# Routing weights, row numbers and running sums of a mixture-of-experts decoder on GpSimd instead of VectorE

## The chip, the cores and the metric

The kernel runs on one core of a Trainium2 chip. The metric is the device time of one execution in microseconds (us). Engines are named as the profile names them: PE is TensorE, DVE is VectorE, ACT is ScalarE, POOL is GpSimd, SP is the engine that issues most DMAs. Each engine works through its own instructions in order; between engines there are only semaphores.

## The reference

A decoder of three layers over 64 sequences of 64 tokens, 128 wide, 16 heads of 8: causal self-attention, cross-attention to a 96-wide context with a feed-forward part, and a layer with rotary attention whose feed-forward part is a mixture of experts. Only the last part is touched:

```
logits = xf @ w_router                        # 4096 tokens, 8 experts
probs = softmax(logits)
topw, topi = top_k(probs, 2)
topw = topw / sum(topw)
g = silu(einsum(xf, wg)); u = einsum(xf, wu)  # 8 experts, hidden 384
eo = einsum(g * u, wd)
out = sum over the two chosen experts of topw * eo
```

Of two chosen experts the weights depend on one number alone, the gap between the two logits: with w = e^gap (gap is negative or zero) the first weight is 1 / (1 + w) and the second w / (1 + w).

## The kernel before, in words

The 4096 tokens are cut into 8 tiles of 512; a tile lies in SBUF as 128 partitions by 4 sub-tiles by 128. Each tile goes through three kinds of job: SELF, CROSS and ROTARY attention. The 24 jobs are put in one order (`JOBS`), in which the kinds of different tiles alternate, and a job has four steps p = 0 to 3, each for a pair of sequences. In a step VectorE finds the maxima of the scores (`rmax`, L1444) and subtracts them (`shifted`, L1448), TensorE transposes them (L1231), ScalarE takes the exponential, TensorE multiplies by the values (L1247), VectorE divides (`rden`, `att`). Around this the table `STEPS` hangs named small steps of the jobs before and after; every engine walks the same table and does its own part of each name, so the table sets the order on each engine.

The names that matter here belong to the choice of experts of one tile, two jobs after its ROTARY job:

- `lg`: TensorE multiplies by the router; ScalarE copies the logits to SBUF.
- `c0` (`choose_dve`): VectorE takes the top values (`top`), the `gap`, marks which logits differ from the top ones (`other`, `keyed`).
- `c1` (`hot_dve`): VectorE makes two one-hot rows (`chosen`).
- `c2` (`carry_dve`): VectorE adds them (`sel`) and carries a running sum over the four sub-tiles (`carried`).
- `w1`: GpSimd raises e to the gap (`w1st`, L1669).
- `rk`: TensorE multiplies by a triangle of ones, which gives each token its rank within its expert (L1172, L1173); ScalarE copies `rank`. It waits for `sel_ready`, which c2 raises.
- `pl` (`place_dve`): VectorE turns rank and expert into the row where the token goes (`pos_i`), and puts the row numbers and both weights beside the tokens in `moved`.
- `m0` to `m7`: GpSimd issues eight indirect DMAs, which scatter the tile's tokens into `moved_dram`, sorted by expert (L1676).

For tiles 0 to 4 all of this lies inside the attention loop. For tiles 5, 6 and 7 it lies in the last stage, beside the experts' blocks: the list `TAIL_AT` says after which block each step comes (c2 and w1 of the three tiles after blocks 2, 9 and 15, their moves after blocks 6 to 13, 13 to 20 and 20 to 27). There are 71 blocks of 128 sorted tokens. For each, SP loads the rows, TensorE transposes them (L824), multiplies by the expert's gate and up weights (L834) and by its down weights (L842), VectorE forms the product and scales the result (L931, L936), and GpSimd scatters it to `y_dram` by an indirect DMA (L798). Blocks before FULL = 33 hold only tokens of tiles 0 to 4. Block 33 and later ones need the rows of all tiles:

```
            if j == FULL:
                store_pads()
                sp.wait_ge(experts_known, 2)
                for k in range(3):
                    sp.wait_ge(rows_moved[k], MOVED * BUFFER_OF.count(k))
```

While moves are being issued (blocks 6 to 28) the function `scattered` lets GpSimd scatter results only at half the rate of the blocks; after that it catches up.

GpSimd also makes the factors of the normalisations, in a helper `step` that waits for the step before, whatever it is, and, where `last` is given, waits for its own step and raises the semaphore with an instruction of its own (L1606 to L1614). These factors (`st`, `st2`), the sums of rotated keys and queries (L1684, L1686), and two copies of a normalised tile (`ap2`, L1661 and L1665) stand in the same queue as w1 and the moves.

Of the kernel before, what the change touches and what calls it, by code (L numbers as in the profile page):

```python
# [24 lines left out]
I32 = mybir.dt.int32  # L25
ALU = mybir.AluOpType
# [3 lines left out]
P = 128  # L30
# [332 lines left out]
def _build(nc, ctx, a, out):  # L363
# [24 lines left out]
    b2 = sb("b2", [P, E])  # L388

    w_exp = sb("w_exp", [P, EXPERTS, W_ALL])  # L390
    small = sb("small", [P, 20])

    fres = [sb(f"fres{r}", [P, SUB, E]) for r in range(4)]
    cin = [sb(f"cin{r}", [P, SUB, CE]) for r in range(2)]
# [123 lines left out]

    dve_chain = sem("dve_chain")
    sel_ready = sem("sel_ready")  # L520
    gap_ready = sem("gap_ready")
    weight_ready = sem("weight_ready")
    doubled = sem("doubled")
    rows_known = sem("rows_known")
# [39 lines left out]
    def choose_dve(dve, n):  # L564

        V, t, u = nc.vector, TILE_OF[n], used("lg", n)
        dve.wait_ge(ring_drained[u.bank], u.drained())
        for s in range(SUB):
            last = V.max(out=top[:, s, :], in_=logits[:, s, :])
        in_turn(dve, last)  # L570
        wait(dve, weight_ready, t)
        V.tensor_tensor(gap[:], top[:, :, 1], top[:, :, 0], ALU.subtract).then_inc(gap_ready, 1)
        for k in range(2):
            last = V.tensor_tensor(other[:, k], logits[:], per_expert(top[:, :, k]), ALU.not_equal)
        in_turn(dve, last)
        for k in range(2):
            last = V.scalar_tensor_tensor(keyed[:, k], other[:, k], float(EXPERTS), numbers, ALU.mult, ALU.add)
        in_turn(dve, last)

    def hot_dve(dve, n):  # L580

        V = nc.vector
        in_turn(dve, V.tensor_reduce(first_at[:, 0], keyed[:, 0], AX.X, ALU.min))
        in_turn(dve, V.tensor_tensor(chosen[:, 0], numbers, per_expert(first_at[:, 0]), ALU.is_equal))
        in_turn(dve, V.scalar_tensor_tensor(keyed[:, 1], chosen[:, 0], float(EXPERTS), keyed[:, 1], ALU.mult, ALU.add))
        in_turn(dve, V.tensor_reduce(first_at[:, 1], keyed[:, 1], AX.X, ALU.min))
        in_turn(dve, V.tensor_tensor(chosen[:, 1], numbers, per_expert(first_at[:, 1]), ALU.is_equal))

    def carry_dve(dve, n):

        V, t = nc.vector, TILE_OF[n]
        V.tensor_copy(carried[:, 0, :], region_at[:] if t == 0 else carried[:, SUB, :])
        in_turn(dve, V.tensor_tensor(sel[:], chosen[:, 0], chosen[:, 1], ALU.add))
        for s in range(SUB):
            add = V.tensor_tensor(carried[:, s + 1, :], carried[:, s, :], sel[:, s, :], ALU.add)
            if s < SUB - 1:
                in_turn(dve, add)
            else:
                add.then_inc(sel_ready, 1)

    def place_dve(dve, n):

        V, t, u = nc.vector, TILE_OF[n], used("rk", n)
        dve.wait_ge(ring_drained[u.bank], u.drained())
        in_turn(dve, V.tensor_tensor(at_expert[:], chosen[:], rank[:, 0:SUB, :].unsqueeze(1)
                                     .broadcast_to([P, 2, SUB, EXPERTS]), ALU.mult))
        in_turn(dve, V.reduce_sum(pos_f[:], at_expert[:], AX.X))
        r = BUFFER_OF[t]
        wait(dve, rows_moved[r], MOVED * EARLIER[t])
        V.tensor_copy(pos_i[r][:], pos_f[:])  # L610
        rows = const[:, C_ROW:C_ROW + 2 * SUBS].rearrange("p (k s) -> p k s", k=2)[:, :, t * SUB:(t + 1) * SUB]
        V.tensor_copy(moved[r][:].bitcast(I32)[:, :, :, E], rows)
        dve.wait_ge(weight_ready, t + 1)
        in_turn(dve, V.tensor_scalar(wsum[:], w1st[:], 1.0, None, ALU.add))
        in_turn(dve, V.reciprocal(moved[r][:, 0, :, E + 1], wsum[:]))
        V.tensor_tensor(moved[r][:, 1, :, E + 1], w1st[:], moved[r][:, 0, :, E + 1], ALU.mult).then_inc(rows_known, 1)

    def row_blocks(dve, out, add):

# [818 lines left out]
    def _(dve):  # L1438
# [43 lines left out]
        def cast_weights():  # L1482

            dve.wait_ge(weights_loaded, 16 * N_LOADS)
            V.tensor_copy(in_slots(w_xqk[:, 0, :]), by_slot(w_x[:, 0, :]))
            V.tensor_copy(in_slots(w_xqk[0:CE, 1, :]), by_slot(w_x[0:CE, 1, :]))
            V.tensor_copy(in_slots(ident_slots[:]), by_slot(ident))
            for k in range(2):
                V.tensor_scalar(in_slots(w_f[:, k, :]), by_slot(w_given_f[:, k, :]), cols[:, 5:6], None, ALU.mult)
            V.tensor_scalar(w_f[:, 2, :], w_f[:, 2, :], cols[:, 5:6], None, ALU.mult)  # L1490
            V.tensor_scalar(w_r[:], w_r[:], cols[:, 6:7], None, ALU.mult).then_inc(const_ready, 1)
            V.tensor_scalar(region_at[:], const[:, C_IOTA:C_IOTA + EXPERTS], float(REGION), None, ALU.mult)
            dve.wait_ge(pads_zero, 1)
            V.tensor_copy(pads.bitcast(I32)[:, :, E], const[:, C_PAD:C_PAD + EXPERTS + DUMMIES]).then_inc(pads_ready, 1)

# [20 lines left out]
        def use(name, n):  # L1516
            kind, t = KIND_OF[n], TILE_OF[n]
            if name == "st":
                if kind == SELF:
                    dve.wait_ge(x_loaded[t], 16)  # L1520
                else:
                    u = used("wo" if kind == CROSS else "ff", JOB_OF[t, kind - 1])
                    dve.wait_ge(ring_drained[u.bank], u.drained())
                stats_of(NORMS["st", n], xs[t])
            elif name == "ap" and n < 2:
                apply_first(n)
            elif name == "casts":
                cast_weights()
            elif name == "k0":
                first_out(name)  # L1530
            elif name == "st2":
                u = used("wo", n)
                dve.wait_ge(ring_drained[u.bank], u.drained())
                stats_of(NORMS["st2", n], hres)
            elif name == "c0":
                choose_dve(dve, n)
            elif name == "c1":
                hot_dve(dve, n)
            elif name == "c2":
                carry_dve(dve, n)  # L1540
            elif name == "pl":
                place_dve(dve, n)
            elif name in TABLES_A:
                table_a_dve(dve, name)
            elif name in TABLES_B:
                table_b_dve(dve, name)
            elif name in ("wo", "ff", "qr", "kr") or (kind == ROTARY and name in ("q", "k")):
                u = used(name, n)
                if name == "ff":
                    dve.wait_ge(b2_added, t + 1)  # L1550
                elif name == "wo" and kind == ROTARY:
                    wait(dve, base_ready, t)
                    dve.wait_ge(third_rows, t + 1)
                elif name in ("q", "qr"):
                    wait(dve, q_rotated, t)
                elif name in ("k", "kr"):
                    wait(dve, k_rotated, t)
                dve.wait_ge(ring_filled, u.filled())
                ps_g = ring[u.bank]
                drained = ring_drained[u.bank]  # L1560
                by_sub = ps_g[:].rearrange("p (s e) -> p s e", s=SUB)
                if name == "ff" or name == "wo" and kind == SELF:
                    V.tensor_tensor(xs[t], by_sub, xs[t], ALU.add).then_inc(drained, 1)  # L1563
                elif name == "wo":
                    V.tensor_tensor(hres[:], by_sub, fres[t % 4][:], ALU.add).then_inc(drained, 1)
                else:
                    k = ("q", "qr", "k", "kr").index(name)
                    V.tensor_tensor(by_seq(rope[:, k, :]), by_seq(ps_g[:]), table(C_SIN if k % 2 else C_COS), ALU.mult)\
                     .then_inc(drained, 1)
# [23 lines left out]
    @block.gpsimd  # L1593
    def _(pool):
        G = nc.gpsimd
        eps5, eps6, neg_half, zero, base_e = [small[:, SUB * k:SUB * k + SUB] for k in range(5)]
        G.memset(eps5, 1e-5)
        G.memset(eps6, 1e-6)
        G.memset(zero, 0.0)
# [50 lines left out]
        def use(name, n):  # L1650
# [9 lines left out]
            elif name == "ap2":  # L1660
# [3 lines left out]
                wait(pool, rows_moved[b], MOVED * EARLIER[t])  # L1664
                G.tensor_copy(moved[b][:, 1, :, 0:E], hn[b]).then_inc(doubled, 1)  # L1665
            elif name == "w1":
                wait(pool, rows_known, t)
                pool.wait_ge(gap_ready, t + 1)
                G.tensor_tensor(w1st[:], base_e, gap[:], ALU.pow).then_inc(weight_ready, 1)  # L1669
            elif name in MOVES:  # L1670
                b, (s, k) = BUFFER_OF[t], divmod(MOVES.index(name), 2)
                pool.wait_ge(rows_known, t + 1)
                pool.wait_ge(doubled, t + 1)
                if t in MOVE_SLOTS:
                    pool.wait_ge(scores_ready, PAIRS_BEFORE[name, t])
# [58 lines left out]
```

## Time and profile before

| what | before |
|---|---|
| median of 3 runs | 629.41 us (629.35 to 630.78) |
| the profiled execution | 625.43 us |
| its span, first to last instruction | 623.6 us |
| mean granted clock of TensorE in it | 0.985 of 2.4 GHz |
| attention loop, until the first block's transpose | 0 to 445.7 us |
| blocks and the final sum | 445.7 to 623.6 us |

The times of the runs and the profiled execution are different executions; the rows below all come from the profiled one. Its 625.43 us are the span and 1.8 us around it. In a list of instructions in order of time each row has the start, the length, the engine, the line, the operation and the tile written from the tiles read, and, in brackets, how long the engine stood idle before it and what ended that. In the chain of waits each row is a piece of the way that ended last: what was running, or what was waited for, at that time.

### The profile page before, as it was taken

To read this page: it belongs to the slowest core of one execution; us is meant where nothing else is said; L and a number is where in the kernel's file an instruction comes from. 1 tells how busy PE (TensorE), PEld (TensorE's weight loads), DVE (VectorE), ACT (ScalarE), POOL (GpSimd) and SP (SyncE) were. 2 spreads that over 40 slices of the span, in tenths; PEclk is the share of its full clock that TensorE was granted. 3 is DMA by queue.
4 is the path that set the end of the run, shared out by engine and by line. 5 is a ranking of instruction groups with operands and counts; after the bars stand their busy time and mean duration, and the time that the engine had idled before them with its cause. 6 is when DMAs were issued, how large, how long until landed. Compare 5 with 4: busy or idle time off the path is not lost.

```text
span 623.6 us, 28754 instructions
## 1 busy us (share of the span) xinstructions
PE 558.8 (90%) x11801; PEld 449.6 (72%) x11801; DVE 468.2 (75%) x1147; ACT 386.4 (62%) x805; POOL 259.8 (42%) x365
## 2 busy tenths in 40 slices
PE   4899999899999988999999899887799999999990
PEld 2677767667666766676667666665699999999980
DVE  5888888788878799888998989899565673433552
ACT  2766667566656675658676555643666666676650
POOL 5111111111211144445365564737257777744551
PEclk9999999999999999999999999998999999999996
DMA  6323222201000101010010010110132123432445
GB/s 160 98 87 100 72 73 70 84 19 34 21 7 29 37 4 33 29 49 31 6 59 26 28 38 15 38 33 29 50 82 80 57 87 87 112 95 79 131 141 172
DMA packets 45215, 38.64 MB, mean 62 GB/s; under 512 B 11504, under 2 KB 37808, under 8 KB 45088
## 3 DMA queue, kind: packets, MB, share of 16 engines
q1 hardware_dynamic: 36688, 23.96, 13.4%
q0 software_dynamic: 4320, 8.92, 4.4%
q10 hardware_dynamic: 4080, 3.93, 2.1%
q8 instruction: 96, 1.57, 1.0%
q14 instruction: 31, 0.25, 0.1%
HBM read 18.75 MB, written 12.01 MB: 49 GB/s over the span
## 4 chain that ended last, share of the span: by engine, by line
PE 60%; DVE 22%; issue 6%; POOL 5%; ACT 3%; DMA 3%; SPq 0%; POOLq 0%; DVEq 0%; ACTq 0%
PE ps_s L834 13%; PE ring L1231 8%; PE ring L1185 7%; DVE rmax L1444 7%; PE ring L842 6%; DVE shifted L1448 6%; PE ps_s L1219 5%; PE ring L1247 5%; PE ring L1072 3%; PE ps_s L1200 2%; PE ring L1164 2%; PE ring L1078 2%; DVE stats L1468 2%; POOL moved_dram L1676 2%; PE ring L1160 2%
## 5 line engine op out<-in xcount | busy, mean ns | idle before, releaser
L1278 ACT ACTIVATE probsT<-ring 128x512 f32<-128x512 f32 x192 | 104.5, 594 | 112.8 <-PE ring L1231 111.9
L1444 DVE TENSOR_REDUCE rmax<-ps_s 128x16 f32<-128x1024 f32 x96 | 117.1, 1220 | 15.8 <-PE ps_s L1219 14.6
L1448 DVE TENSOR_TENSOR shifted<-ps_s,rmax 128x1024 f32<-128x1024 f32 x96 | 117.6, 1225 | 10.2 <-PE ring L1072 0.5
L1231 PEld LDWEIGHTS ring<-const,shifted 128*128 128x128 f32 x768 | 83.7, 142 | 42.4 <-issue 40.6
L1231 PE MATMUL ring<-const,shifted 128*128 128x128 f32 x768 | 106.9, 282 | 4.5 <-DVE room L1563 2.1
L931 DVE TENSOR_TENSOR room<-room,ps_s 128x384 f32<-128x384 f32 x71 | 39.3, 554 | 75.6 <-PE ring L842 57.0
L1247 PEld LDWEIGHTS ring<-vbd,probsT 128*32 128x32 f32 x6144 | 63.1, 110 | 42.3 <-issue 25.6
L798 POOL DMA_INDIRECT y_dram<-room x71 | 70.2, 988 | 53.0 <-DVE room L936 40.2
L834 PE MATMUL ps_s<-room 128*128 128x128 f32 x648 | 81.5, 276 | 1.4 <-issue 0.7
L1247 PE MATMUL ring<-vbd,probsT 128*32 128x18 f32 x6144 | 72.3, 187 | 8.4 <-issue 5.9
L834 PEld LDWEIGHTS ps_s<-room 128*128 128x128 f32 x648 | 76.7, 192 | 2.2 <-issue 1.4
L1676 POOL DMA_INDIRECT moved_dram<-moved,pos_i x56 | 55.7, 994 | 46.9 <-PE ps_s L1219 24.4
L1609 POOL TENSOR_TENSOR pt<-mv,small 128x4 f32<-128x4 f32 x24 | 4.8, 200 | 164.4 <-DVE mv L1473 164.4
L1219 PE MATMUL ps_s<-room,qT 32*64 32x256 f32 x1536 | 63.8, 394 | 2.8 <-DVE shifted L1448 2.1
L842 PE MATMUL ring<-w_exp,room 128*128 x426 | 59.1, 275 | 0.5 <-DVE room L936 0.5
L875 ACT ACTIVATE room<-w_exp 128x768 f32 x54 | 45.4, 843 | 19.5 <-issue 19.0
L842 PEld LDWEIGHTS ring<-w_exp,room 128*128 128x128 f32 x426 | 53.2, 192 | 0.7 <-issue 0.7
L1349 ACT ACTIVATE vbd<-ring 64x256 f32<-64x256 f32 x96 | 38.2, 398 | 13.0 <-PE ring L1078 12.1
L1458 DVE RECIPROCAL rden<-ring 128x16 f32<-128x16 f32 x96 | 23.8, 248 | 16.3 <-PE ring L1247 15.7
L896 ACT ACTIVATE room<-ps_s 128x384 f32<-128x384 f32 x71 | 33.7, 474 | 2.9 <-PE ps_s L834 2.9
L1609 POOL TENSOR_TENSOR rstd<-pt,small 128x4 f32<-128x4 f32 x32 | 33.1, 1035 | 2.5
L1200 PE MATMUL ps_s<-maskb,identb 32*64 32x256 bf16 (+1 forms) x1024 | 24.1, 256 | 8.1 <-DVE shifted L1448 6.7
(199 smaller groups left out, 912.9 us busy)
## 6 DMA issues: line engine op xcount, KB each, us to landing
room<-kS SPq DMA_DIRECT2D x92, 64.0 KB
room<-moved_dram SPq DMA_DIRECT2D x71, 65.0 KB, 1.9
room<-y_dram ACTq DMA_DIRECT2D x10, 256.0 KB, 3.1
room<-in_x SPq DMA_DIRECT2D x8, 256.0 KB, 4.2
cin<-in_ctx SPq DMA_DIRECT2D x8, 192.0 KB, 2.8
w_exp<-in_L_ffn_wg SPq DMA_DIRECT2D x8, 192.0 KB, 3.0
w_exp<-in_L_ffn_wu SPq DMA_DIRECT2D x8, 192.0 KB, 3.1
w_exp<-in_L_ffn_wd SPq DMA_DIRECT2D x8, 192.0 KB, 3.5
```

Of the source, the lines that this page charges most:

```text
L798: G.indirect_dma_start(out=y_dram, in_=yb[r], in_offset=None, out_offset=bass.IndirectOffsetOnAxis(ap=xb[r].bitcast(I32)[:, E:E + 1], axis ...
L834: last = mm(bank[r][:, k * P:(k + 1) * P], w, xbT[r], start=True, stop=True)
L842: last = mm(y_bank[r], hh[r][:, k * P:(k + 1) * P], weights(e, W_DOWN + k * E, E), start=(k == 0), stop=(k == HC - 1))
L875: nc.scalar.activation(w_held[c % HELD], w, ACT.Copy).then_inc(w_copied, 1)
L1185: last = mm(ps_g[:, some], w, (cT if kind == CROSS and name == "k" else xT)[:, some], start=True, stop=True)
L1219: last = mm(ps_s[SEQ * b:SEQ * b + SEQ, g], qT[r][some, tok:tok + SEQ], kbd[r][some, :, tok:tok + SEQ], start=not causal, stop=True)
L1231: last = nc.tensor.transpose(ring[u.bank][:, k * P:(k + 1) * P], flat[:, c:c + P], ident)
L1247: last = mm(ring[u.bank][rows, c:c + 2 * (D + 1)], probsT[p % 2][:, k, rows], vbd[r][:, at:at + 2 * (D + 1)], start=True, stop=True)
L1278: nc.scalar.activation(probsT[p % 2][:, 4 * g:4 * g + 4, :], ring[u.bank][:].rearrange("p (k c) -> p k c", c=P), ACT.Exp, scale=SCALE)\
L1444: V.reduce_max(rmax[p % 2][:].rearrange("p (g k) -> p g k", g=GROUPS), ps_s, AX.X).then_inc(rmax_ready, 1)
L1448: V.tensor_tensor(shifted[p % 2][:].rearrange("p (g k) s -> p g k s", g=GROUPS), ps_s, rmax[p % 2][:].rearrange("p (g k) -> p g k", g=GROU ...
L1676: G.indirect_dma_start(out=moved_dram, in_=moved[b][:, k, s, :], in_offset=None, out_offset=bass.IndirectOffsetOnAxis(ap=pos_i[b][:, k, s: ...
```

## The change

Per tile, three things leave VectorE. The subtraction that makes `gap`, the sum 1 + w, its reciprocal, the second weight and the row numbers go to GpSimd's step `w1`, in which the reciprocal becomes a power with exponent -1. All of c2 goes to GpSimd, with the copy of the last carried row written as an addition of zeros (`no_rank`). VectorE keeps the maxima, the comparisons and, of pl, the three operations up to `pos_i`. Each of these steps on GpSimd goes through the helper `step`. Four semaphores change: `top_ready` replaces `gap_ready`, `hot_ready` is new (c1 done), GpSimd raises `sel_ready` and `weight_ready`, and the moves wait for `weight_ready` too.

```diff
 choose_dve:
         dve.wait_ge(ring_drained[u.bank], u.drained())
+        wait(dve, weight_ready, t)
         for s in range(SUB):
             last = V.max(out=top[:, s, :], in_=logits[:, s, :])
-        in_turn(dve, last)
-        wait(dve, weight_ready, t)
-        V.tensor_tensor(gap[:], top[:, :, 1], top[:, :, 0], ALU.subtract).then_inc(gap_ready, 1)
+        last.then_inc(top_ready, 1)
+        dve.wait_ge(top_ready, t + 1)
 hot_dve:
+        wait(dve, sel_ready, TILE_OF[n])
...
-        in_turn(dve, V.tensor_tensor(chosen[:, 1], numbers, per_expert(first_at[:, 1]), ALU.is_equal))
-
-    def carry_dve(dve, n):
-
-        V, t = nc.vector, TILE_OF[n]
-        V.tensor_copy(carried[:, 0, :], region_at[:] if t == 0 else carried[:, SUB, :])
-        in_turn(dve, V.tensor_tensor(sel[:], chosen[:, 0], chosen[:, 1], ALU.add))
-        for s in range(SUB):
-            add = V.tensor_tensor(carried[:, s + 1, :], carried[:, s, :], sel[:, s, :], ALU.add)
...
+        V.tensor_tensor(chosen[:, 1], numbers, per_expert(first_at[:, 1]), ALU.is_equal).then_inc(hot_ready, 1)
+        dve.wait_ge(hot_ready, TILE_OF[n] + 1)
 place_dve:
-        V.tensor_copy(pos_i[r][:], pos_f[:])
-        rows = const[:, C_ROW:C_ROW + 2 * SUBS].rearrange("p (k s) -> p k s", k=2)[:, :, t * SUB:(t + 1) * SUB]
-        V.tensor_copy(moved[r][:].bitcast(I32)[:, :, :, E], rows)
-        dve.wait_ge(weight_ready, t + 1)
-        in_turn(dve, V.tensor_scalar(wsum[:], w1st[:], 1.0, None, ALU.add))
-        in_turn(dve, V.reciprocal(moved[r][:, 0, :, E + 1], wsum[:]))
-        V.tensor_tensor(moved[r][:, 1, :, E + 1], w1st[:], moved[r][:, 0, :, E + 1], ALU.mult).then_inc(rows_known, 1)
+        V.tensor_copy(pos_i[r][:], pos_f[:]).then_inc(rows_known, 1)
 gpsimd, use(name, n):
             elif name == "w1":
+                b = BUFFER_OF[t]
+                pool.wait_ge(top_ready, t + 1)
+                step(gap[:], top[:, :, 1], top[:, :, 0], ALU.subtract)
+                step(w1st[:], base_e, gap[:], ALU.pow)
+                step(wsum[:], w1st[:], one, ALU.add)
+                step(moved[b][:, 0, :, E + 1], wsum[:], minus_one, ALU.pow)
+                wait(pool, rows_moved[b], MOVED * EARLIER[t])
+                rows = const[:, C_ROW:C_ROW + 2 * SUBS].rearrange("p (k s) -> p k s", k=2)[:, :, t * SUB:(t + 1) * SUB]
+                G.tensor_copy(moved[b][:].bitcast(I32)[:, :, :, E], rows)
+                step(moved[b][:, 1, :, E + 1], w1st[:], moved[b][:, 0, :, E + 1], ALU.mult, weight_ready)
+            elif name == "c2":
+                if t == 0:
+                    pool.wait_ge(const_ready, 1)
                 wait(pool, rows_known, t)
-                pool.wait_ge(gap_ready, t + 1)
-                G.tensor_tensor(w1st[:], base_e, gap[:], ALU.pow).then_inc(weight_ready, 1)
+                pool.wait_ge(hot_ready, t + 1)
+                step(carried[:, 0, :], region_at[:] if t == 0 else carried[:, SUB, :], no_rank[:], ALU.add)
+                step(sel[:], chosen[:, 0], chosen[:, 1], ALU.add)
+                for s in range(SUB):
+                    step(carried[:, s + 1, :], carried[:, s, :], sel[:, s, :], ALU.add,
+                         sel_ready if s == SUB - 1 else None)
             elif name in MOVES:
...
                 pool.wait_ge(rows_known, t + 1)
+                pool.wait_ge(weight_ready, t + 1)
```

The order of the tables does not change; what a name does on each engine does. On GpSimd in the last stage, around c2 and w1 of tile 6 (which come after block 9), stood before, with `vbd` the buffer of tile 6's rows and L798 the scatters of results:

```order
L798 DMA y_dram<-room 10112x128 [waits y_copied]
L1676 DMA moved_dram<-moved,pos_i 66432x130 [waits doubled,rows_known] x2
L798 DMA y_dram<-room 10112x128 [waits y_copied]
L1669 TENSOR_TENSOR w1st<-small,gap 128x4 [waits gap_ready,rows_known]
L1676 DMA moved_dram<-moved,pos_i 66432x130 [waits doubled,rows_known] x2
```

And now stands, in the same place between the same DMAs:

```order
L784 DMA y_dram<-room 10112x128 [waits y_copied]
L1682 DMA moved_dram<-moved,pos_i 66432x130 [waits doubled,weight_ready,rows_known] x2
L784 DMA y_dram<-room 10112x128 [waits y_copied]
L1597 TENSOR_TENSOR carried<-carried,no_rank 128x8 [waits pool_step,hot_ready,rows_known]
L1597 TENSOR_TENSOR sel<-chosen 128x32 [waits pool_step]
L1597 TENSOR_TENSOR carried<-carried,sel 128x8 [waits pool_step] x4
L1597 TENSOR_TENSOR gap<-top 128x4 [waits pool_step,top_ready]
L1597 TENSOR_TENSOR w1st<-small,gap 128x4 [waits pool_step]
L1597 TENSOR_TENSOR wsum<-w1st,small 128x4 [waits pool_step]
L1597 TENSOR_TENSOR vbd<-wsum,small 128x4 [waits pool_step]
L1663 CAST vbd<-const 128x8
L1597 TENSOR_TENSOR vbd<-w1st,vbd 128x4 [waits pool_step]
```

One instruction became twelve, all ahead of the remaining moves of tile 5; the same replacement stands at tiles 5 and 7.

In the attention loop, around c2 and w1 of tile 3, GpSimd's queue was this, with the last step of a normalisation at its head and a move of tile 2 behind it:

```order
L1609 TENSOR_TENSOR shift<-small,pt 128x4
L1676 DMA moved_dram<-moved,pos_i 66432x130
L1669 TENSOR_TENSOR w1st<-small,gap 128x4
L1676 DMA moved_dram<-moved,pos_i 66432x130 x2
L1684 TENSOR_TENSOR kS<-room 128x512
```

And is now:

```order
L1597 TENSOR_TENSOR shift<-small,pt 128x4
L1682 DMA moved_dram<-moved,pos_i 66432x130
L1597 TENSOR_TENSOR carried<-carried,no_rank 128x8
L1597 TENSOR_TENSOR sel<-chosen 128x32
L1597 TENSOR_TENSOR carried<-carried,sel 128x8 x4
L1597 TENSOR_TENSOR gap<-top 128x4
```

So c2, which TensorE's rk waits for, now follows a move of the tile before on GpSimd.

On VectorE, from the end of c1 on, of a tile in the loop, stood before (L1444 to L1460 are the attention's own work):

```order
L587 TENSOR_TENSOR chosen<-const,first_at 128x32 [waits dve_chain]
L592 COPY carried<-carried 128x8 [waits dve_chain]
L593 TENSOR_TENSOR sel<-chosen 128x32
L595 TENSOR_TENSOR carried<-carried,sel 128x8 [waits dve_chain] x4
L1458 RECIPROCAL rden<-ring 128x16 [waits ring_filled]
L1460 TENSOR_TENSOR att<-ring,rden 128x128 [waits rden_ready]
L1444 TENSOR_REDUCE rmax<-ps_s 128x16 [waits scores_ready]
```

And now, with the same work at L1444, L1446 and L1430:

```order
L590 TENSOR_TENSOR chosen<-const,first_at 128x32 [waits dve_chain]
L1444 RECIPROCAL rden<-ring 128x16 [waits ring_filled,hot_ready]
L1446 TENSOR_TENSOR att<-ring,rden 128x128 [waits rden_ready]
L1430 TENSOR_REDUCE rmax<-ps_s 128x16 [waits scores_ready]
L1434 TENSOR_TENSOR shifted<-ps_s,rmax 128x1024 [waits rmax_ready,ring_filled]
```

The six operations of c2 are gone there; in the same way the subtraction of c0 is gone above them, and below them the four operations of pl behind `pos_i`.

## Rows read from the trace of the kernel before

**Rows 1.** The page: busy us, share of the span and instructions of each engine.

```profile
PE 558.8 (90%) x11801; PEld 449.6 (72%) x11801; DVE 468.2 (75%) x1147; ACT 386.4 (62%) x805; POOL 259.8 (42%) x365
```

**Rows 2.** The chain of waits in the last stage: start, length, what.

```profile
493.41 0.55 DVE room L931
...
515.91 2.78 DMA moved_dram<-moved,pos_i
...
519.48 1.91 DMA room<-moved_dram
```

**Rows 3.** TensorE in order of time, at block 33.

```profile
521.43 0.33 PE L824 MATMUL ring<-const,room 128*128 128x128 f32 x1 [1.34 <-DMA room<-moved_dram]
```

**Rows 4.** GpSimd in order of time, in the last stage.

```profile
470.74 1.00 POOL L1676 DMA_INDIRECT moved_dram<-moved,pos_i  x1 [1.40 <-DVE moved L616]
...
475.87 0.97 POOL L798 DMA_INDIRECT y_dram<-room  x1 [0.30 <-issue]
476.86 1.04 POOL L1669 TENSOR_TENSOR w1st<-small,gap 128x4 f32<-128x4 f32 x1
478.11 1.03 POOL L1676 DMA_INDIRECT moved_dram<-moved,pos_i  x1 [0.20 <-issue]
```

**Rows 5.** The chain of waits around tile 0's c2 and pl.

```profile
245.65 0.17 DVE carried L592
...
246.72 0.60 DVE room L1563
...
250.86 0.08 DVE moved L612
...
251.42 0.18 DVE rden L1458
```

**Rows 6.** The chain of waits around tile 4's c0 and pl.

```profile
411.85 1.06 DVE gap L572
...
423.98 1.13 DVE pos_i L610
...
426.10 0.18 DVE rden L1458
```

**Rows 7.** The chain of waits at rk of tiles 2 and 3.

```profile
338.70 0.38 PE ring L1172 x2
...
379.11 0.38 PE ring L1172 x2
```

**Rows 8.** GpSimd: two steps in order of time; groups by shape (busy us, mean ns).

```profile
373.58 0.20 POOL L1609 TENSOR_TENSOR pt<-mv,rstd 128x4 f32<-128x4 f32 x1
373.86 0.20 POOL L1609 TENSOR_TENSOR shift<-small,pt 128x4 f32<-128x4 f32 x1
...
L1609 POOL TENSOR_TENSOR rstd<-pt,small 128x4 f32<-128x4 f32 x32 | 33.1, 1035 | 2.5
L1658 POOL TENSOR_TENSOR room<-room,b 128x512 f32<-128x512 f32 x8 | 10.2, 1274 | 14.0 <-ACT xh L1299 13.6 <-POOL rstd L1609 0.4
```

**Rows 9.** GpSimd in order of time, ahead of w1 of tiles 2 and 3.

```profile
337.15 1.04 POOL L1676 DMA_INDIRECT moved_dram<-moved,pos_i  x1 [0.91 <-POOL shift L1609]
338.23 1.05 POOL L1669 TENSOR_TENSOR w1st<-small,gap 128x4 f32<-128x4 f32 x1
...
378.24 1.04 POOL L1669 TENSOR_TENSOR w1st<-small,gap 128x4 f32<-128x4 f32 x1
```

**Rows 10.** Stretches: length, busy us of each engine, granted clock, DMA.

```profile
119.90:122.30 2.40, 0.00 (x0) 0.00 (x0) 1.82 (x2) 1.65 (x4) 0.53 (x2) 1.00 0.42 113
123.50:126.50 3.00, 3.00 (x54) 2.21 (x47) 1.85 (x4) 0.48 (x2) 0.00 (x0) 0.50 0.02 5
```

**Rows 11.** GpSimd and VectorE in order of time, in tile 3's c0.

```profile
372.39 1.11 POOL L1609 TENSOR_TENSOR rstd<-pt,small 128x4 f32<-128x4 f32 x1
...
372.40 0.28 DVE L574 TENSOR_TENSOR other<-logits,top 128x32 f32<-128x32 f32 x2
```

More of the change, by code:

```diff
@@ L390, in _build @@
     w_exp = sb("w_exp", [P, EXPERTS, W_ALL])
-    small = sb("small", [P, 20])
+    small = sb("small", [P, 28])
+    no_rank = sb("no_rank", [P, EXPERTS])
     fres = [sb(f"fres{r}", [P, SUB, E]) for r in range(4)]
@@ L520, in _build @@
     sel_ready = sem("sel_ready")
-    gap_ready = sem("gap_ready")
+    top_ready = sem("top_ready")
+    hot_ready = sem("hot_ready")
     weight_ready = sem("weight_ready")
@@ L586, in hot_dve @@
         in_turn(dve, V.tensor_reduce(first_at[:, 1], keyed[:, 1], AX.X, ALU.min))
-        in_turn(dve, V.tensor_tensor(chosen[:, 1], numbers, per_expert(first_at[:, 1]), ALU.is_equal))
-    def carry_dve(dve, n):
-        V, t = nc.vector, TILE_OF[n]
-        V.tensor_copy(carried[:, 0, :], region_at[:] if t == 0 else carried[:, SUB, :])
-        in_turn(dve, V.tensor_tensor(sel[:], chosen[:, 0], chosen[:, 1], ALU.add))
-        for s in range(SUB):
-            add = V.tensor_tensor(carried[:, s + 1, :], carried[:, s, :], sel[:, s, :], ALU.add)
[L596 to L599, printed above, removed]
+        V.tensor_tensor(chosen[:, 1], numbers, per_expert(first_at[:, 1]), ALU.is_equal).then_inc(hot_ready, 1)
+        dve.wait_ge(hot_ready, TILE_OF[n] + 1)
     def place_dve(dve, n):
@@ L1490, in cast_weights @@
             V.tensor_scalar(w_f[:, 2, :], w_f[:, 2, :], cols[:, 5:6], None, ALU.mult)
-            V.tensor_scalar(w_r[:], w_r[:], cols[:, 6:7], None, ALU.mult).then_inc(const_ready, 1)
-            V.tensor_scalar(region_at[:], const[:, C_IOTA:C_IOTA + EXPERTS], float(REGION), None, ALU.mult)
+            V.tensor_scalar(w_r[:], w_r[:], cols[:, 6:7], None, ALU.mult)
+            V.tensor_scalar(region_at[:], const[:, C_IOTA:C_IOTA + EXPERTS], float(REGION), None, ALU.mult)\
+             .then_inc(const_ready, 1)
             dve.wait_ge(pads_zero, 1)
@@ L1538, in use @@
                 hot_dve(dve, n)
-            elif name == "c2":
-                carry_dve(dve, n)
             elif name == "pl":
@@ L1595, in _ @@
         G = nc.gpsimd
-        eps5, eps6, neg_half, zero, base_e = [small[:, SUB * k:SUB * k + SUB] for k in range(5)]
+        eps5, eps6, neg_half, zero, base_e, one, minus_one = [small[:, SUB * k:SUB * k + SUB] for k in range(7)]
+        G.memset(one, 1.0)
+        G.memset(minus_one, -1.0)
+        G.memset(no_rank[:], 0.0)
         G.memset(eps5, 1e-5)
```

## Prediction

> **What bounds the kernel now.** I read the page's busy shares first. TensorE is busy 90% of the span and VectorE 75%, while GpSimd has 42% [rows 1], which looks like room for more. But a share is a mean over two stages: the attention loop (to about 445 us) and the experts' blocks. So next comes the chain of waits, read backwards from the end. In the last stage it steps off TensorE for some 28 us: from 493.41 it runs through GpSimd's scatters one after another, the last move of tile 7 at 515.91, its landing, the load of block 33's rows at 519.48 [rows 2], and only at 521.43 TensorE again, after 1.34 us without work [rows 3]. That is the gate in `experts_sp`: block FULL = 33 may be loaded only when every tile's rows are in moved_dram. GpSimd's own timeline there shows no room: from 470.74 on it issues one indirect DMA after another, each 0.95 to 1.0 us with 0.30 between; even the small `w1st` sits wedged between two of them [rows 4]. So anything put into GpSimd's queue between 470 and 516 us moves block 33 by its whole length.
>
> In the loop I read the same chain around each tile's choice. In tile 0 it runs along VectorE through c1, c2 and pl [rows 5], in tile 4 through c0, c1, c2 and pl, where three small operations took up to 1.13 us [rows 6]. In tiles 1, 2 and 3 it stays on TensorE, through the `rk` matmul itself [rows 7].
>
> **The price of the moved steps.** On VectorE c2 takes 246.72 - 245.65 = 1.07 us, and what leaves pl takes 251.42 - 250.86 = 0.56 [rows 5]; `gap` adds about 0.1. That is 1.7 us a tile.
>
> On GpSimd every step waits for the one before: a small one starts 0.28 us after its predecessor (373.58 to 373.86), and a power takes 1.04 plus that 0.08 [rows 8]. c2 becomes six steps, one with 32 elements per partition (by the slope between 0.20 us for 4 and 1.27 for 512 elements, 0.06 more [rows 8]): 6 x 0.28 + 0.06, say 1.8. w1 becomes subtract, power, add, power, cast, multiply: 3 x 0.28 + 2 x 1.12 = 3.1, and about 0.1 for the cast of eight elements, which no row shows: 3.2. A third cost hides behind it: the last step now hands on through a wait on itself and a separate increment. After such a step an indirect DMA starts 0.91 us later [rows 9], where after today's `w1st` (477.90) it starts 0.2 later [rows 4]. Together 5.9 us between two DMAs, where today 1.27 lie between the end at 476.84 and the start at 478.11: **4.6 to 4.7 more per tile**, taken as 4.7.
>
> The Trainium skill, GPSIMD Engine Reference, section 4.1, sends elementwise work to VectorE because GpSimd is about twice as slow with two inputs. By that factor alone c2 would be 2.1 us instead of 1.8, three times 0.3 more at the end; the rows for small tiles (0.20 against 0.17 us [rows 5, 8]) are nearer, so I keep 1.8.
>
> **Tail.** Three tiles (5, 6, 7) have c2 and w1 there: 3 x 4.7 = 14.1. Before tile 5's first move GpSimd waited 1.40 us for pl [rows 4], of which 0.30 is the ordinary gap, so 1.1 is absorbed: +13.0 us on the last move, hence on block 33. What else becomes late is covered by that: ScalarE's apply_rms of tile 7 (its factors come behind tile 5's steps), and TensorE at rk of tile 7, since sel_ready now comes through GpSimd's backlog; by my walk through the queues each holds TensorE for some 3 us, but without them it would only reach block 33's gate sooner and wait there. After the gate GpSimd lags behind TensorE as it does today.
>
> **Loop.** Tile 0: 1.7 less on VectorE, but rk then waits about 0.3 because GpSimd's c2 ends later: -1.4. Tile 4: `gap` held VectorE 1.06 and is gone (-1.0), c2 goes (-1.0), pos_i's 1.13 had waited for a GpSimd add (-0.9 if it meets none now), and what lies between its end (423.98 + 1.13) and 426.10, 1.0, goes [rows 6]: 3.9; I take -3.5, as one of the operations that stay may be held instead. Tiles 1 to 3 gain nothing, the chain being on TensorE, and lose at rk. GpSimd is in order and has a move ahead of c2, so c2 starts where `w1st` starts now: in tile 2 at 338.23, ending 340.1 with the handover, against rk at 338.70 (+1.4); in tile 3 at 378.24, ending 380.1 against 379.11 (+1.0) [rows 7, 9]. In tile 1 GpSimd is free and only c2's extra 0.7 counts, part of it in slack: +0.4. Sum: -1.4 - 3.5 + 0.4 + 1.4 + 1.0 = -2.1.
>
> **TensorE's clock.** The gate's wait grows from 1.34 us to some 8 (1.3 + 13.0 less the two earlier holds of 3). After 2.4 us without a matmul (119.90 to 122.30) the granted clock was 0.50, the lower level of 1.2 GHz, for 3.0 us [rows 10]; the stage behind the gate is TensorE's alone, so 3.0 us at half clock give 1.5 us: +1.5.
>
> **Sum.** +13.0 - 2.1 + 1.5 = +12.4 us on the profiled execution's 625.43: 637.8. The runs' median is 629.41, 3.98 above that execution: **641.8 us**, said as 642.
>
> **Bounds.** Tail: if GpSimd did its plain steps at VectorE's pace (c2 1.07), the second power at a plain step's 0.28 and the restart in 0.2, a tile would cost 1.07 + 2.3 + 0.3 - 1.27 = 2.4 more and the tail 3 x 2.4 - 1.1 = +6.1. With 0.91 after c2 as well, the power at its slowest 1.11 [rows 11] and nothing absorbed, 5.5 a tile: +16.6. Loop: -5.6 (tiles 0 and 4 in full, no wait at rk) to +2 (tile 0 worth 0.6 and tile 4 1.5, the waits at rk up to 1 us dearer). Clock: 0, if it stays up, to +3, if the low level lasts twice as long.
>
> **Rivals.**
> *Cheap steps*: the tail's lower bound with the loop and clock as forecast, 6.1 - 2.1 + 1.5 = +5.5: 635. For it: the cast and the power with exponent -1 have no row. Against: 32 powers of the same shape agree on 1.035 us [rows 8].
> *GpSimd and VectorE hold each other*: pos_i and gap in tile 4 lasted 1.13 and 1.06 us [rows 6] while a 512-element GpSimd add ran. If the new short steps did that too, VectorE would lose about 1 us in each of c0 and pl of tiles 0 and 4, and the new steps the like: with the tail's upper bound, 16.6 + 2 + 1.5 = +20; halfway, +16: 646 to 649. Against: two `other` operations that start 0.01 us after a power take their usual 0.28 [rows 11]. The Trainium skill, SBUF — State Buffer, section Who interferes with whom, makes the shared port an exclusive lock for the whole instruction, also for a VectorE operation with two SBUF inputs beside a GpSimd one that reads SBUF; by that rule the `other` pair should have waited about 1.1 us, so the trace agrees for the long adds and not for the power.
> *Faster*: VectorE paces the tail as well, so pl comes earlier, the scatters find slack, and the tail costs nothing; the loop gives its -5.6 in full: about 624. It decides from the point where the train of scatters has more than 14 us of idle time between 470 and 516, or where a tile costs less than 2.2 us there. Against: 0.30 us gaps throughout [rows 4].
> *The same*: the tail's cheap bound against the loop's full gain, 6.1 - 5.6 = +0.5: 630; it needs both ends at once.
>
> **Chances.** Forecast 62%, cheap steps 15%, holding each other 15%, faster 4%, the same 4%. 0.3%, about 1.9 us, is what a measurement of this kernel can tell from no change; so slower 92%, same 4%, faster 4%. The range leaves out the faster and the same cases and the far end of the two slower rivals: 635 to 648.
>
> **What the new profile would show.** Right: GpSimd's DMA train in the last stage broken three times by about 5.9 us; the last move about 13 us later against the loop's end; an idle TensorE of 7 us or more ahead of block 33, then a granted clock of 0.5 for some us; VectorE's choice in tile 4 3 to 4 us shorter; short TensorE waits at rk in tiles 2 and 3. Wrong would be: moves that end less than 6 us later (steps cheaper), TensorE waiting elsewhere than at block 33, or a loop that is shorter by 5 us or longer.

## The result, and the profile after

The changed kernel takes 641.77 us (median of 4 runs, 641.26 to 647.77) where the kernel before, with a fourth run, takes 629.38 (627.29 to 630.78): a ratio of 1.0221, 95% interval 1.0155 to 1.0288. So it is slower, and whether by more than 2% the interval leaves open. The profiled execution has 641.26 us with a span of 639.4, 15.8 longer than before.

The page's busy row hides it again. Against [rows 1] VectorE has 10.6 us less and GpSimd 24.0 more, still only 44% of the span:

```profile
PE 568.0 (89%) x11801; PEld 457.2 (72%) x11801; DVE 457.6 (72%) x1059; ACT 387.3 (61%) x805; POOL 283.8 (44%) x456
```

GpSimd's row of DMAs shows where the time went. This is tile 6's part, in order of time, where [rows 4] had one `w1st`:

```profile
481.66 0.97 POOL L784 DMA_INDIRECT y_dram<-room  x1 [0.30 <-issue]
482.65 0.21 POOL L1597 TENSOR_TENSOR carried<-carried,no_rank 128x8 f32<-128x8 f32 x1
...
483.27 1.03 POOL L1597 TENSOR_TENSOR carried<-carried,sel 128x8 f32<-128x8 f32 x4
484.54 0.20 POOL L1597 TENSOR_TENSOR gap<-top 128x4 f32<-128x4 f32 x1 [0.24 <-POOL carried L1597]
484.82 1.04 POOL L1597 TENSOR_TENSOR w1st<-small,gap 128x4 f32<-128x4 f32 x1
...
486.22 1.01 POOL L1597 TENSOR_TENSOR vbd<-wsum,small 128x4 f32<-128x4 f32 x1
487.19 0.20 POOL L1663 CAST vbd<-const 128x8 int32<-128x8 f32 x1
487.34 0.20 POOL L1597 TENSOR_TENSOR vbd<-w1st,vbd 128x4 f32<-128x4 f32 x1
488.45 1.06 POOL L1682 DMA_INDIRECT moved_dram<-moved,pos_i  x1 [0.91 <-POOLq L1602]
```

From the end of one DMA (482.63) to the start of the next (488.45) are 5.82 us, against 1.27. c2 has 1.89 of it with its handover (the wait for its own last step, and the increment of `sel_ready`), w1 3.00 (484.54 to 487.54), the restart of the DMAs 0.91. There are three such breaks, and the chain of waits arrives at the gate, block 33, later; the rows that answer to [rows 2]:

```profile
530.91 2.28 DMA moved_dram<-moved,pos_i
...
533.98 1.87 DMA room<-moved_dram
535.89 0.48 PE ring L810
```

I count from the first block's transpose, the end of the loop: 445.68 before, 448.09 after. The last move went from 515.91 - 445.68 = 70.23 to 530.91 - 448.09 = 82.82, **+12.59**. TensorE in order of time shows that it now stands in three places, where [rows 3] had one:

```profile
472.78 0.30 PE L810 MATMUL ring<-const,room 128*128 128x128 f32 x1 [2.48 <-ACT room L876]
...
502.64 0.41 PE L1158 MATMUL ring<-sel,const 128*128 128x32 f32 x2 [2.42 <-POOLq L1602]
...
535.89 0.48 PE L810 MATMUL ring<-const,room 128*128 128x128 f32 x1 [4.59 <-DMA room<-moved_dram]
```

The first waits for ScalarE, which waits for factors that stand behind tile 5's steps on GpSimd (POOLq is GpSimd's queue, L1602 the increment in its helper `step`):

```profile
471.20 1.28 ACT L1303 ACTIVATE moved<-hres,rstd 128x128 f32<-128x128 f32 x4 [2.78 <-POOLq L1602]
```

The second is rk of tile 7, behind GpSimd's c2. These two waits are no cost of their own: TensorE still reaches block 33 too early, by 4.59 us. Stretches around these waits (length, busy us of the engines, granted clock, DMA) show what follows each of them:

```profile
472.78:476.00 3.22, 2.83 (x15) 2.67 (x15) 2.05 (x4) 1.86 (x4) 2.89 (x4) 0.67 0.40 107
...
506.00:509.00 3.00, 3.00 (x20) 3.00 (x20) 1.34 (x5) 1.23 (x3) 2.01 (x2) 0.66 0.07 22
...
535.89:538.90 3.01, 3.01 (x15) 3.01 (x16) 0.00 (x0) 1.12 (x2) 2.33 (x3) 0.53 0.38 102
538.90:542.00 3.10, 3.10 (x30) 3.10 (x30) 1.03 (x3) 2.16 (x5) 2.47 (x3) 1.00 0.42 117
```

The span's 15.8 us split so: +2.4 in the loop, +12.05 from its end to block 33 (75.75 to 87.80), +1.3 behind it (102.2 to 103.5).

In the loop TensorE waits for GpSimd's c2 at rk of tiles 2 and 3, the matmuls of [rows 7]:

```profile
340.05 0.41 PE L1158 MATMUL ring<-sel,const 128*128 128x32 f32 x2 [1.29 <-POOLq L1602]
...
382.10 0.41 PE L1158 MATMUL ring<-sel,const 128*128 128x32 f32 x2 [1.60 <-POOLq L1602]
```

Tile 4 is where the profile differs most from the forecast. VectorE and GpSimd in order of time, in its c0 and pl:

```profile
414.77 1.26 POOL L1692 TENSOR_TENSOR qT<-room 128x512 f32<-128x512 f32 x1 [1.78 <-DVE room L1553]
...
414.99 1.19 DVE L576 TENSOR_TENSOR other<-logits,top 128x32 f32<-128x32 f32 x2
...
425.51 1.01 POOL L1597 TENSOR_TENSOR w1st<-small,gap 128x4 f32<-128x4 f32 x1
...
425.88 0.21 DVE L597 TENSOR_TENSOR at_expert<-chosen,rank 128x64 f32<-128x64 f32 x1
...
426.38 0.17 DVE L602 CAST pos_i<-pos_f 128x8 int32<-128x8 f32 x1
...
427.51 1.22 DVE L1430 TENSOR_REDUCE rmax<-ps_s 128x16 f32<-128x1024 f32 x1 [0.47 <-PE ps_s L1205]
...
441.41 1.23 DVE L1430 TENSOR_REDUCE rmax<-ps_s 128x16 f32<-128x1024 f32 x1 [1.09 <-PE ps_s L1205]
```

The stall of 1.06 us that lay on `gap` [rows 6] now lies on the two `other` operations, the next ones beside the same GpSimd add; the one on `pos_i` (1.13) is gone. Beside the short `w1st`, `at_expert`, also with two inputs, takes 0.21 us. The same holds beside the new power in tile 0 of a kernel below, e4 (`moved<-wsum` from 249.44 for 1.01 us, `at_expert` at 249.88 for 0.21): these short steps don't hold VectorE. VectorE needs 2.7 us less from MAX to the end of pl (411.45 to 426.01 before, 414.59 to 426.46 after), but then waits for TensorE twice, 0.47 and 1.09 us. The granted clock was 0.52 from 426 to 429, and 0.79 and 0.64 in the two stretches from 438 to 444; before, it was 0.57 from 423 to 426 and 1.00 from 429 on. From the end of pl to the first block it is 2.0 us longer than before.

### The profile page after: what moved, and what is told of

Its sections match the earlier page's. It is cut to its first block, busy times and chain, and to the rows that moved or that the text cites. A ratio compares the mean times of both kernels' runs of the same rounds, so it can differ in the third digit from the quotient of the medians.

```text
span 639.4 us, 28826 instructions
## 1 busy us (share of the span) xinstructions
PE 568.0 (89%) x11801; PEld 457.2 (72%) x11801; DVE 457.6 (72%) x1059; ACT 387.3 (61%) x805; POOL 283.8 (44%) x456
## 4 chain that ended last, share of the span: by engine, by line
PE 57%; DVE 21%; issue 7%; POOL 7%; DMA 4%; ACT 3%; SPq 0%; POOLq 0%; DVEq 0%; ACTq 0%
PE ps_s L820 13%; PE ring L1217 7%; PE ring L1171 7%; DVE rmax L1430 7%; PE ring L828 6%; DVE shifted L1434 6%; PE ps_s L1205 5%; PE ring L1233 5%; PE ring L1058 3%; PE ps_s L1186 2%; PE ring L1150 2%; DVE stats L1454 2%; PE ring L1064 2%; POOL moved_dram L1682 1%; DMA cin<-in_ctx 1%
## 5 line engine op out<-in xcount | busy, mean ns | idle before, releaser
L1430 DVE TENSOR_REDUCE rmax<-ps_s 128x16 f32<-128x1024 f32 x96 | 117.2, 1221 | 17.2 <-PE ps_s L1205 15.9
L1217 PEld LDWEIGHTS ring<-const,shifted 128*128 128x128 f32 x768 | 85.0, 144 | 41.0 <-issue 40.4
L1217 PE MATMUL ring<-const,shifted 128*128 128x128 f32 x768 | 108.5, 285 | 2.3 <-DVE room L1548 1.1
L820 PE MATMUL ps_s<-room 128*128 128x128 f32 x648 | 84.7, 283 | 1.4 <-issue 0.6
L820 PEld LDWEIGHTS ps_s<-room 128*128 128x128 f32 x648 | 79.8, 198 | 2.2 <-issue 1.6
L1205 PE MATMUL ps_s<-room,qT 32*64 32x256 f32 x1536 | 65.1, 399 | 2.7 <-DVE shifted L1434 2.0
L828 PE MATMUL ring<-w_exp,room 128*128 x426 | 60.4, 280 | 0.5 <-DVE room L922 0.5
L828 PEld LDWEIGHTS ring<-w_exp,room 128*128 128x128 f32 x426 | 54.6, 196 | 0.7 <-issue 0.7
L1444 DVE RECIPROCAL rden<-ring 128x16 f32<-128x16 f32 x96 | 23.9, 249 | 18.7 <-PE ring L1233 17.8
L876 ACT ACTIVATE room<-ring 128x128 f32<-128x128 f32 x71 | 19.6, 276 | 23.2 <-PE ring L810 20.7
```

The source lines that it names most:

```text
L820: last = mm(bank[r][:, k * P:(k + 1) * P], w, xbT[r], start=True, stop=True)
L828: last = mm(y_bank[r], hh[r][:, k * P:(k + 1) * P], weights(e, W_DOWN + k * E, E), start=(k == 0), stop=(k == HC - 1))
L1205: last = mm(ps_s[SEQ * b:SEQ * b + SEQ, g], qT[r][some, tok:tok + SEQ], kbd[r][some, :, tok:tok + SEQ], start=not causal, stop=True)
L1217: last = nc.tensor.transpose(ring[u.bank][:, k * P:(k + 1) * P], flat[:, c:c + P], ident)
L1430: V.reduce_max(rmax[p % 2][:].rearrange("p (g k) -> p g k", g=GROUPS), ps_s, AX.X).then_inc(rmax_ready, 1)
```

## The experiments

All kernels below were timed in turn with the kernel before. The last columns come from one profiled execution each, in us: tile 0 from its router product to tile 1's; the loop from tile 0's router product to the first block; the last move after the first block; TensorE's wait at block 33 (none: no wait there). The ratio and its interval are taken over the single runs, so they differ a little from the quotient of the two medians that the text gives.

| kernel | ratio to before | 95% interval | tile 0 | loop | last move | wait at 33 |
|---|---|---|---|---|---|---|
| before | 1 | | 55.44 | 209.10 | 70.23 | 1.34 |
| changed | 1.0221 | 1.0155 to 1.0288 | 54.68 | 210.78 | 82.82 | 4.59 |
| e1 loop only | 0.9979 | 0.9948 to 1.0011 | 54.75 | 211.40 | 70.18 | 1.82 |
| e2 last stage only | 1.0216 | 1.0172 to 1.0260 | 55.48 | 209.35 | 82.96 | 4.68 |
| e3 c2 only | 1.0076 | 1.0044 to 1.0109 | 54.49 | 211.56 | 75.35 | 3.54 |
| e4 w1 only | 1.0141 | 1.0100 to 1.0182 | 57.84 | 209.92 | 79.67 | 7.37 |
| e7 idle steps among moves | 1.0223 | 1.0174 to 1.0271 | 57.75 | 211.21 | 82.82 | 9.25 |
| e8 idle steps behind moves | 0.9994 | 0.9962 to 1.0025 | 57.65 | 211.16 | 70.12 | 1.70 |
| e9 changed, third rate | 1.0143 | 1.0101 to 1.0185 | 54.68 | 209.30 | 78.42 | 4.01 |
| e11 before, third rate | 0.9984 | 0.9955 to 1.0013 | 57.47 | 211.33 | 66.29 | none |
| e5 mixed loop | 0.9952 | 0.9923 to 0.9981 | 54.51 | 209.09 | 70.14 | 1.50 |
| e12 c2 of tile 0 only | 0.9955 | 0.9925 to 0.9986 | 54.49 | 208.69 | 71.53 | 1.51 |
| e13 c2 of tiles 1 to 4 | 1.0029 | 0.9997 to 1.0062 | 55.56 | 214.56 | 70.20 | 1.43 |
| e10 mixed, third rate | 0.9895 | 0.9845 to 0.9945 | 54.49 | 209.55 | 66.20 | none |

Eight kernels (e1 to e5, e10, e12, e13) use one edit, shown here in its main lines: two lists say for which tiles c2 and w1 stand on GpSimd; for the others VectorE runs the code of before.

```diff
+C2_ON_POOL = (0, 1, 2, 3, 4)
+W1_ON_POOL = (0, 1, 2, 3, 4)
...
 choose_dve:
+        if t in W1_ON_POOL:
+            last.then_inc(top_ready, 1)
+            dve.wait_ge(top_ready, t + 1)
+        else:
+            in_turn(dve, last)
+            V.tensor_tensor(gap[:], top[:, :, 1], top[:, :, 0], ALU.subtract).then_inc(top_ready, 1)
...
 place_dve:
+        if t in W1_ON_POOL:
+            V.tensor_copy(pos_i[r][:], pos_f[:]).then_inc(rows_known, 1)
+            return
...
 DVE use:
+            elif name == "c2" and t not in C2_ON_POOL:
+                carry_dve(dve, n)
...
 POOL use:
+            elif name == "w1" and t not in W1_ON_POOL:
+                wait(pool, rows_known, t)
+                pool.wait_ge(top_ready, t + 1)
+                G.tensor_tensor(w1st[:], base_e, gap[:], ALU.pow).then_inc(weight_ready, 1)
...
-            elif name == "c2":
+            elif name == "c2" and t in C2_ON_POOL:
```

**Which stage.**

```diff
+C2_ON_POOL = W1_ON_POOL = (0, 1, 2, 3, 4)   # e1
+C2_ON_POOL = W1_ON_POOL = (5, 6, 7)         # e2
```

> Tiles 0 to 4 as in the changed kernel, tiles 5, 6 and 7 (in the last stage) as before. Theory, the queue of GpSimd in the last stage: the 12.4 us between the two kernels come from GpSimd's own time between the moves of tiles 5 to 7, so without it the time falls back to that of the kernel before, 629 us, give or take what the loop does: its trace says +1.7 (631), the prediction said -2.1 (627). Block 33 then waits about 1.3 us for its rows. Rival, the cost lies with the choice in every tile (TensorE waiting at rk, GpSimd and VectorE holding each other): five of eight tiles keep it, 12.4 x 5 / 8 = 7.8, 637 us.

> The counterpart: tiles 0 to 4 as before, tiles 5, 6 and 7 as in the changed kernel. Theory (GpSimd's queue in the last stage): nearly all of the loss stays, 640 to 642 us, and the loop ends where it did before (445 to 447 us). Rival (cost in every tile alike): 12.4 x 3 / 8 = 4.7, 634 us.

e1 took 628.3 us against 631.07, e2 642.76. The whole loss is in the three tiles of the last stage; the five tiles of the loop cost nothing that shows. The rival (cost in every tile) is out.

**Which part.**

```diff
+C2_ON_POOL, W1_ON_POOL = (0, 1, 2, 3, 4, 5, 6, 7), ()   # e3
+C2_ON_POOL, W1_ON_POOL = (), (0, 1, 2, 3, 4, 5, 6, 7)   # e4
```

> In all tiles only the running sums (c2) go to GpSimd; the weights and row numbers stay on VectorE, the power of e on GpSimd as before. Theory: in the last stage c2 is 1.65 us of GpSimd and 0.24 until the next step, 1.9 per tile, 5.7 for three, less 1.1 that block 33 has to give: +4.6; the loop keeps the waits of TensorE at rk in tiles 2 and 3 and VectorE's gap of 1.06 us, +1 to +3; together 635 to 637 us. Rival, the wait of TensorE at rk for GpSimd is the cost: all of it comes with c2, 641 us.

> In all tiles only the weights and row numbers (w1) go to GpSimd; the running sums stay on VectorE. Theory: the break in GpSimd's row of DMAs is 5.82 us with both parts and 1.27 before; w1 has 5.82 - 1.27 - 1.9 = 2.65 of it, three times 8.0, less 1.1: +6.9 in the last stage; in the loop no wait at rk for GpSimd and less of VectorE, -1 to -3; together 633 to 636 us. Rival, the wait at rk for GpSimd is the cost: without c2 on GpSimd it is gone, 627 to 629 us.

e3 took 634.77 us, just under the 635 to 637 expected; e4 took 638.59, more than the 633 to 636. Between two DMAs of tile 6 lie 3.16 us in e3 (481.76 to 484.92), 3.94 in e4 (481.13 to 485.07): 1.89 and 2.67 above the 1.27 of before, as reckoned. But in e4 TensorE also waited ahead of an early block, since tile 4's moves now ended later than the loop could hide:

```profile
448.15 0.33 PE L837 MATMUL ring<-const,room 128*128 128x128 f32 x1 [1.56 <-DMA room<-moved_dram]
```

That delay and 3 x 2.67 make 9.6, and less the 1.1 that tile 5's first move absorbs 8.5; e4's last move came 9.4 us later, so some 0.9 of it is not accounted for. With no wait of rk for GpSimd in e4, the rival, by which that wait was the cost, is out too.

**Time in the queue, or what waits for it.** In e7 and e8 the kernel before gets instructions that nobody reads.

```diff
 experts_pool:
             steps(tail_steps(j))
+            if j in (2, 9, 15):        # e7; (28, 34, 40) in e8
+                steps((("idle", LAST),))
 POOL use:
+            elif name == "idle":       # six sums, subtract, add, power, cast, multiply, own tile
```

> The kernel before, with added work on GpSimd that nobody reads: after blocks 2, 9 and 15 eleven instructions of the sizes of the moved ones, on a tile of their own, with the same last wait. Theory, GpSimd's own time between the moves is the cost: each break in its row of DMAs grows from 1.27 to about 5.9 us, the last move and block 33 come 12 to 14 us later, 641 to 644 us. Rival, the cost is in what waits for the moved steps (TensorE at rk for the sums, the moves for the weights): nobody waits for these, 629 to 632 us.

> The same idle instructions, as many, after blocks 28, 34 and 40, that is behind the last move. Theory: nothing but results to scatter stands behind them in GpSimd's queue, and there are 24 buffers for those, so 629 to 631 us. Rival, GpSimd's instructions cost time wherever they stand (they hold VectorE's port or slow the DMAs): as much as in the run with them among the moves, 641 us.

e7 took 644.12 us, e8 628.91, where before has 629.49. GpSimd in e7, in order of time, and then TensorE at block 33:

```profile
487.72 1.03 POOL L1692 DMA_INDIRECT moved_dram<-moved,pos_i  x1 [0.20 <-issue]
488.79 3.31 POOL L1614 TENSOR_TENSOR idle<-idle 128x8 f32<-128x8 f32 x9
...
492.23 0.19 POOL L1614 TENSOR_TENSOR idle<-idle 128x4 f32<-128x4 f32 x1
493.31 1.06 POOL L1692 DMA_INDIRECT moved_dram<-moved,pos_i  x1 [0.89 <-POOL idle L1614]
```

```profile
539.48 0.48 PE L828 MATMUL ring<-const,room 128*128 128x128 f32 x1 [9.25 <-DMA room<-moved_dram]
```

The same work, ahead of the last move, costs all that the change costs, though no engine reads it; behind the last move it costs nothing. What counts is GpSimd's time between the moves. That GpSimd and VectorE hold each other is excluded as the cause: e8 has as many of these short steps beside VectorE's work on the blocks, and in the changed kernel the steps between the moves kept about the lengths of [rows 8], 0.20 to 0.25 us and 1.01 to 1.04 for a power.

**Shortening the queue.** e9 and e11 let GpSimd scatter results at a third of the blocks' rate while moves are issued; no instruction changes, only the order.

```diff
 scattered:
-    beside = MOVES_FROM + (min(j, MOVES_TO - 1) - MOVES_FROM + 1) // 2
+    beside = MOVES_FROM + (min(j, MOVES_TO - 1) - MOVES_FROM + 1) // 3
```

> The changed kernel; while moves are issued GpSimd scatters results at a third of the rate of the blocks instead of half. This takes four scatters of 1.26 us from between the moves, and puts them behind the last one. Theory, the row of DMAs on GpSimd sets the time of block 33: it comes 4 to 5 us earlier, 636 to 638 us. Rival, the changed kernel's time is lost where TensorE waits for GpSimd's steps (the factors of the normalisation and rk) or by its clock: 640 us or more.

> The kernel before with the third rate of scatters alone. Theory: block 33's wait of 1.3 us goes, and no more than that, since TensorE works without a break up to there: ratio 0.997 to 0.999. Under this theory the last stage before had 1.3 us to gain from a shorter queue and, past the slack, everything to lose from a longer one. Rival, every us of GpSimd's queue counts in both directions: 4.6 us, 0.993.

e9 took 637.81 us, its last move 4.4 us earlier than in the changed kernel. e11 took 628.64 against 630.81, ratio 0.9984: the wait at block 33 is gone, and the gain stays far below the 3.9 us by which the last move came earlier (the interval ends at 0.9955, 2.8 us, and includes no gain). So one us of queue is one us of time only past the slack; by its wait the kernel before had at most 1.3 us to gain there.

**What the loop has to gain.**

```diff
+C2_ON_POOL, W1_ON_POOL = (0, 4), (1, 2, 3)   # e5; e10 with // 3 as in e9
+C2_ON_POOL, W1_ON_POOL = (0,), ()            # e12
+C2_ON_POOL, W1_ON_POOL = (1, 2, 3, 4), ()    # e13
```

> The last stage as before; in the loop the running sums go to GpSimd in tiles 0 and 4 only, the weights and row numbers in tiles 1, 2 and 3 only. Theory: in the loop the change helps where VectorE was late and hurts where TensorE then waits at rk. In the traces so far, from one tile's router product to the next one's, the running sums gave 0.95 us in tile 0 and 1.0 in tile 4, the weights 0.2 and 0.3 in tiles 1 and 2: together -2 to -2.5 us, a ratio to the kernel before of 0.996. Rival: the differences between loops are falls of TensorE's clock that come and go, and nothing is gained: ratio 1.000.

> The kernel before with the running sums of tile 0 alone on GpSimd. In the traces so far TensorE stands 2.10 us in tile 0 where VectorE makes these sums, and in four of six executions its granted clock then fell to 0.5 and the tile took 57.5 to 57.8 us instead of 55.4; where GpSimd makes them it stands 1.1 us, the clock stayed up in all six, and the tile took 54.5 to 54.8. Theory, this one wait is most of what the loop has to gain: no fall in the profile, tile 0 at 54.5 to 54.8, and in the median 1 us for the wait and two thirds of 2.3 for the clock, -2.5 us, ratio 0.996. Rival, the loop's gains lie in tiles 1 to 4: 0.999 to 1.000.

> The counterpart: the running sums of tiles 1 to 4 on GpSimd, tile 0 and the last stage as before. Theory: tile 0 keeps its wait of 2.10 us; tiles 2 and 3 lose 2 us each at rk and tile 4 gains 1.0, so +2 to +3 us, ratio 1.003 to 1.005. Rival (gains in tiles 1 to 4): 0.996 to 0.998.

e5 took 625.92 us against 629.49, e12 626.91 and e13 631.98 against 628.77. c2 of tile 0 alone gives as much as the mixture; c2 in the other loop tiles gives nothing, and may lose: its interval, 0.9997 to 1.0062, just includes no change (e13's profiled loop also met a granted clock of 0.50 at its end, from 443 to 449 us). TensorE's rows and the granted clock suggest how 1 us less of one wait can give 2 to 3 us. First e7, which has tile 0 as before, then e12:

```profile
251.30 1.22 PE L1235 MATMUL ring<-const,shifted 128*128 128x128 f32 x8 [2.10 <-DVE room L1567]
...
254.00:257.00 3.00, 3.00 (x98) 1.50 (x96) 1.66 (x10) 0.69 (x1) 0.00 (x0) 0.50 0.00 0
```

```profile
245.96 1.06 PE L1244 MATMUL ring<-const,shifted 128*128 128x128 f32 x8 [1.12 <-DVE room L1577]
...
249.00:252.00 3.00, 2.59 (x90) 1.97 (x81) 2.76 (x10) 1.68 (x4) 1.27 (x2) 1.00 0.17 64
```

With c2 on VectorE TensorE stands 2.10 us, and in four of seven executions (e4, e7, e8, e11) the clock then fell to 0.50 and tile 0 took 2.0 to 2.4 us more. With c2 on GpSimd it stands 1.1 us, and the clock held in all seven. This rests on one profile per kernel; the runs agree, with a mean granted clock of 0.979 over the twelve runs of e12, 0.975 in e13 and 0.975 in the kernel before beside them. That the shorter wait is what kept the clock up is argued from this, not tested by itself.

**A kernel that beats both.**

> The mixed loop (last stage as before) together with the third rate of scatters while moves are issued. Theory: the last move comes 4 to 5 us earlier, so TensorE no longer waits for block 33's rows (1.3 us in the kernel before) and keeps its clock there; beside the mixed loop's 0.9952 that gives 0.992 to 0.993, 624 to 625 us where before is 629.5. Rival, block 33 is then held by something else (the loads' buffers, since results lie longer, or TensorE itself): 0.995, as without it.

e10 took 624.2 us against 630.81, ratio 0.9895 (0.9845 to 0.9945), and no wait at block 33 is left. The two parts alone give 0.9952 x 0.9984 = 0.9936, inside that interval.

## Why the prediction was right, and where not

- **Queue in the last stage, +13.0**: right. A break of 5.82 us stood against 5.9, the first move 3.4 us later against 3.6, the last 12.6 against 13.0; e2, e7 and e8 show that this alone carries the loss. The two earlier waits of TensorE, put at some 3 us each, were 2.48 and 2.42; yet "TensorE waiting elsewhere than at block 33" also stood among the signs of being wrong. In the runs e2's ratio is 13.6 us (10.8 to 16.4), where queue and clock together were forecast at 14.5. c2 took 1.65 us without handover, 1.5 times VectorE's 1.07 [rows 5]. The Trainium skill (GPSIMD Engine Reference, section 4.1) has GpSimd about twice as slow for operations with two inputs; these small tiles stayed below that. The cast, which had no row, took 0.20.
- **Loop, -2.1**: the profile shows +1.7 from tile 0's router product on, the runs of e1 -1.3 (-3.3 to +0.7). Tile by tile, as profiled: -0.8, +0.1, +2.0, +1.1, -0.7 against -1.4, +0.4, +1.4, +1.0, -3.5. The failed step is tile 4's, 0.7 us gained of 3.5. The 1.0 of `gap` was not gained: the stall went over to `other`; the forecast had set aside 0.4 for such a case. By the Trainium skill (SBUF — State Buffer, section Who interferes with whom) a VectorE operation with two inputs in SBUF contends with a GpSimd one that reads SBUF. The trace agrees here: the two `other` operations ended at 416.18, GpSimd's add at 416.03. VectorE did become 2.7 us faster, but TensorE set the pace next and gave 2.0 of it back, which the forecast had not looked for. The prediction's own signs were "3 to 4 us shorter" for VectorE's choice in tile 4 and, of being wrong, "a loop that is shorter by 5 us or longer": the first was missed, and in the profiled loop the second came true, if it means longer than before.
- **Clock, +1.5**: right in size, +1.3 behind the gate, with 0.53 granted for 3.0 us, close to the 0.50 of [rows 10]. "Idle 7 us or more" at the gate missed: 4.59. The forecast of some 8 had taken off the two earlier holds (2.48, 2.42), but not the low clock after each. By the granted clocks of 0.67 and 0.78 in the 6.2 us after the first, and 0.77 and 0.66 in the 6 us from 503 to 509, that is about 1.7 us each time, an estimate. Where rk doesn't hold it, TensorE does stand 7.37 (e4) and 9.25 (e7).
- **Sum**: the profile came to 641.26 where the sum said 637.8, mostly by the loop; and the median lies 0.5 us above that profile, where I had carried over 3.98. The two misses cancel, so 641.8 against 641.77 is partly luck. The 3.98 should have warned: the profiled execution of before was one in which tile 0's clock held, and its mean granted clock was 0.985, where 23 other runs of the same kernel have 0.975 on average.
- **Rivals**: cheap steps are out by the break of 5.82 us, holding each other by e7, e8 and the 0.21 us of `at_expert` beside a power, the faster case (a row of DMAs with slack) by e2 and e7, where the last move comes 12.6 us later or more, and no change by the ratio itself.

## What to carry to other kernels

Ask of each engine not how busy it is, but what stands behind an instruction in its queue: an engine at 42% can have no room at all in the 45 us that decide. The same steps cost 2.2% ahead of the last move and nothing behind it. Before a saving on one engine is counted, find who is late next. Where a clock can fall, compare medians, not one profile each.

## What the hardware showed unexpectedly

After the same wait of 2.10 us TensorE's clock fell in four executions and held in three, with the same code on TensorE around it; where it fell, tile 0 took 2.0 to 2.4 us more, which is more than the wait that VectorE's c2 added (1.0). A VectorE operation's stall beside a 512-element GpSimd add went with the place and not with the operation: when `gap` (1.06 us) was taken away, the `other` pair after it, also with two SBUF inputs, took 1.19. In the changed kernel `at_expert` of tile 5 met such an add too and took 1.10 us (at 474.51), against 0.21 beside a power of 128x4.
